# A two-layer sparse graph attention on one core: list and pack a pair of row tiles in one stream step, attend one step sooner

### What is the reference?

```python
def gat(h, adj, W, a_src, a_dst, heads):       # layer 0: 1 head of 128, layer 1: 4 heads of 32
    Wh = h @ W                                  # (8192,128) @ (128,128)
    e = leaky_relu(Wh.a_src + (Wh.a_dst).T, 0.2)
    e = where(adj > 0, e, -inf)                 # adj: 8192 x 8192 int32, about 5 ones in a row
    return softmax(e, axis=-1) @ Wh

h = relu(layernorm(x));  x = x + gat(h, adj, L0 weights, 1 head)
h = relu(layernorm(x));  x = x + gat(h, adj, L1 weights, 4 heads)
```

### Which lines change?

LAG goes from 4 to 3 and TABLE_LAG from 5 to 4. VectorE lists pair g-1 in the first half of step g and packs the same pair in the second half, where it packed pair g-2 before, and ScalarE and TensorE do note_lists, distances, spans and owner_info for g-1 in an order to match. Eleven of the twelve early passes move one step forward, so each of them still sees the same pairs; the one of step 31 stays.

```diff
--- before.py
+++ after.py
@@ -33,8 +33,8 @@
 L0_BUFS = 3
 EARLY_BUFS = 2
 TAIL_BUFS = 6
-LAG = 4
-TABLE_LAG = 5
+LAG = 3
+TABLE_LAG = 4
 SLOPE = 0.2
 EPS = 1e-5
 BIG = 1e30
@@ -53,10 +53,10 @@
 Pass = namedtuple("Pass", "step first tiles slot slots")
 
 OCT = 2 * QUAD
-STREAM_PASSES = [Pass(16, 0, OCT, 0, 1), Pass(17, OCT, OCT, 0, 1), Pass(19, 2 * OCT, OCT, 0, 1),
-                 Pass(22, 3 * OCT, OCT, 0, 1), Pass(24, 3 * OCT, OCT, 1, 1), Pass(25, 4 * OCT, OCT, 0, 1),
-                 Pass(26, 2 * OCT, OCT, 1, 1), Pass(27, 10 * QUAD, QUAD, 0, 2), Pass(28, OCT, OCT, 1, 1),
-                 Pass(29, 11 * QUAD, QUAD, 0, 2), Pass(30, 4 * OCT, OCT, 1, 1), Pass(31, 12 * QUAD, QUAD, 0, 2)]
+STREAM_PASSES = [Pass(15, 0, OCT, 0, 1), Pass(16, OCT, OCT, 0, 1), Pass(18, 2 * OCT, OCT, 0, 1),
+                 Pass(21, 3 * OCT, OCT, 0, 1), Pass(23, 3 * OCT, OCT, 1, 1), Pass(24, 4 * OCT, OCT, 0, 1),
+                 Pass(25, 2 * OCT, OCT, 1, 1), Pass(26, 10 * QUAD, QUAD, 0, 2), Pass(27, OCT, OCT, 1, 1),
+                 Pass(28, 11 * QUAD, QUAD, 0, 2), Pass(29, 4 * OCT, OCT, 1, 1), Pass(31, 12 * QUAD, QUAD, 0, 2)]
 
 
 class Count:
@@ -796,51 +796,45 @@
                 nc.scalar.activation(std[:, 0:2], mean_var[:, :, 1], ACT.Sqrt, bias=eps_col[:, 0:1])\
                     .then_inc(std_ready, 1)
 
-            def stream_step(g, b, steady, folding=True):
+            def stream_step(g, folding):
 
 
                 a = g - LAG
-                attending = steady or a >= 0
-                if steady or a >= 1:
-                    residual(0, a - 1, (b - 1) % 2)
-                if steady or g >= 2:
-                    distances(g - 2)
-                if steady or a >= 1:
+                if a >= 1:
+                    residual(0, a - 1, (a - 1) % 2)
                     deviations(a - 1)
-                    relu_pair(a - 1, a - 1, a + 1, not steady and a == 1)
-                if attending:
+                if a >= 0:
                     exps(0, a)
-                if g - 1 in at_step:
-                    early_exps(at_step[g - 1])
-                if steady or a >= 1:
-                    copy_ht(a - 1, not steady and a == 1)
+                if a >= 1:
+                    relu_pair(a - 1, a - 1, a + 1, a == 1)
+                    copy_ht(a - 1, a == 1)
                     copy_table(a - 1, a - 1)
                 if folding and g > 1:
-                    copy_code(g + 1, 1 - b % 2, 0, True)
-                if steady or g >= 2:
-                    store_picks(g - 2)
-                if attending:
-                    if steady or a >= 1:
+                    copy_code(g + 1, (g + 1) % 2, 0, True)
+                if a >= 0:
+                    if a >= 1:
                         act.wait_ge(sums_ready, a)
                     weigh(a)
                 note_lists(g - 1)
-                if attending:
+                if g - 1 in at_step:
+                    early_exps(at_step[g - 1])
+                distances(g - 1)
+                if a >= 0:
                     weigh_packed(a)
-                if steady or a >= 1:
+                store_picks(g - 1)
+                if a >= 1:
                     store_table(a - 1)
-                if steady or a + 1 >= 0:
+                if a + 1 >= 0:
                     act.wait_ge(picks_stored, a + 2)
-                    load_picks(a + 1, a + 1, (b + 1) % 2, steady or a + 1 >= 2)
+                    load_picks(a + 1, a + 1, (a + 1) % 2, a + 1 >= 2)
                 if folding:
-                    copy_code(g + 1, 1 - b % 2, 1, True)
+                    copy_code(g + 1, (g + 1) % 2, 1, True)
 
             act.wait_ge(empty_row_stored, 32)
             for g in range(1, NG):
-                stream_step(g, g % 2, False, g + 1 < NG)
-            residual(0, NG - LAG - 1, 1)
+                stream_step(g, g + 1 < NG)
+            residual(0, NG - LAG - 1, (NG - LAG - 1) % 2)
             early_exps(stream - 1)
-            distances(NG - 2)
-            store_picks(NG - 2)
             note_lists(NG - 1)
             distances(NG - 1)
             store_picks(NG - 1)
@@ -1056,41 +1050,40 @@
                     fold(n // (2 * QUARTERS), n % (2 * QUARTERS), n >= 2 * QUARTERS)
             pe.wait_ge(q_tab_ready, NQ)
 
-            def stream_step(g, b, steady, folding=True):
+            def stream_step(g, folding):
                 a = g - LAG
-                if folding and g > 1:
+                first = folding and g > 1
+                if first:
                     fold(g + 1, 0)
-                if steady or a >= 0:
-                    send_back(a, b, 1)
-                if folding and g > 1:
+                if a >= 0:
+                    send_back(a, a % 2, 1)
+                if first:
                     fold(g + 1, 1)
-                if steady or g >= 2:
-                    owner_info(g - 2)
-                if folding and g > 1:
                     fold(g + 1, 2)
-                if steady or a >= 1:
-                    turn(a - 1, not steady and a == 1)
-                if folding and g > 1:
+                if a >= 1:
+                    turn(a - 1, a == 1)
+                if first:
                     fold(g + 1, 3)
-                if steady or a >= 1:
-                    project(1, a - 1, not steady and a == 1)
+                if a >= 1:
+                    project(1, a - 1, a == 1)
+                if a >= 0:
+                    send_probs(a, a % 2, 1)
                 if folding:
                     fold(g + 1, 4)
+                spans(g - 1)
+                if folding:
                     fold(g + 1, 5)
-                if steady or a >= 0:
-                    send_probs(a, b, 1)
+                owner_info(g - 1)
                 if folding:
                     fold(g + 1, 6)
-                if steady or a >= 0:
+                if a >= 0:
                     sum_rows(0, a)
                 if folding:
                     fold(g + 1, 7)
-                spans(g - 1)
 
             for g in range(1, NG):
-                stream_step(g, g % 2, False, g + 1 < NG)
+                stream_step(g, g + 1 < NG)
             send_back(NG - LAG, (NG - LAG) % 2, 1)
-            owner_info(NG - 2)
             spans(NG - 1)
             owner_info(NG - 1)
             for a in range(NG - LAG, NG):
@@ -1766,125 +1759,100 @@
 
 
                 a, p = g - LAG, g % 2
-                listing, packing, attending, norming = g >= 1, g >= 2, a >= 0, a >= 1
-                lists, packs, norm = Listing(g - 1, 1 - p), Packing(g - 2), Norm(a - 1)
+                attending, norming = a >= 0, a >= 1
+                lists, packs, norm = Listing(g - 1, 1 - p), Packing(g - 1), Norm(a - 1)
                 summing = g - 1 in at_step
                 summed = Early(at_step[g - 1]) if summing else None
                 if attending:
                     put_back(0, a)
                     add_direct(a)
-                if listing:
-                    lists.split_first()
+                lists.split_first()
                 first_codes_of(g, p, 0)
-                if packing:
-                    packs.take_spans()
-                if listing:
-                    lists.rest_after(0)
-                if norming:
-                    norm.stats()
+                lists.rest_after(0)
                 first_found(g, p, 0)
                 if attending:
                     after = add_packed(0, a)
-                if listing:
-                    lists.split_rest(1)
+                lists.split_rest(1)
+                if norming:
+                    norm.stats()
+                if attending:
+                    after = leaky(0, a, after)
+                lists.rest_after(1)
+                drop_first(g, p, 0)
+                if attending:
+                    after = mask(0, a, after)
+                lists.split_rest(2)
+                if norming:
+                    norm.aggregate()
+                if attending:
+                    after = row_max(0, a, after)
+                lists.rest_after(2)
+                lists.keys_of_found()
+                if attending:
+                    minus_max(0, a, after)
+                other_codes_of(g, p, 0)
+                lists.note_left()
+                lists.candidates()
+                if norming:
+                    norm.invert_std()
+                lists.find_self()
+                other_found(g, p, 0)
+                lists.drop_self()
+                if norming:
+                    norm.shifts()
+                lists.first_keys()
+                if attending:
+                    after = row_total(0, a)
+                lists.early_keys()
+                if attending:
+                    after = invert(0, after)
+                lists.second_keys()
+                if attending:
+                    normalise(0, a, after)
+                lists.later_candidates()
                 if summing:
                     summed.add_rows()
                     summed.add_own()
```

(110 more changed lines are left out.)

### What does the profiler show before the change?

The page is one execution under the profiler, slowest core; times in us unless marked ns, Lnnn a source line. Parts: engine busy times, 40 slices in busy tenths (PEclk is TensorE's granted clock), DMA queues, the critical chain, the costliest instruction groups (busy, mean ns, idle before and its releaser), DMA issues.

```text
span 1154.7 us, 17647 instructions
## 1 busy us (share of the span) xinstructions
PE 849.0 (74%) x4400; PEld 619.5 (54%) x4400; DVE 712.1 (62%) x3443; ACT 594.0 (51%) x1746; POOL 654.2 (57%) x663
## 2 busy tenths in 40 slices
PE   2785797787877787787778778786345278888886
PEld 0452254455455454565455555455345278888786
DVE  7234457656764667657764777766623766666675
ACT  2772356766676667666666656765433122221221
POOL 1000543444345457574557777777776777777773
PEclk9886568888888878878887887876576586666777
DMA  9999999999999999999999999992122233333331
GB/s 297 417 340 368 408 400 402 405 382 399 407 386 399 386 399 401 393 388 372 408 405 389 382 377 386 402 347 46 40 46 60 43 72 71 69 72 72 72 77 45
DMA packets 86432, 324.21 MB, mean 281 GB/s; under 512 B 16862, under 2 KB 41793, under 8 KB 53568
## 3 DMA queue, kind: packets, MB, share of 16 engines
q1 hardware_dynamic: 49328, 277.65, 60.9%
q0 software_dynamic: 20544, 37.49, 12.6%
q10 hardware_dynamic: 16464, 7.98, 2.7%
HBM read 316.02 MB, written 12.85 MB: 285 GB/s over the span
## 4 chain that ended last, share of the span: by engine, by line
PE 24%; DMA 22%; POOL 20%; issue 12%; ACT 11%; DVE 8%; SPq 2%; ACTq 1%; POOLq 0%; DVEq 0%
DMA ring<-adj 21%; PE ps_code L1044 10%; POOL shared L575 8%; POOL ring L575 7%; PE ps_sum L974 3%; PE ps_sum L979 3%; POOL shared L542 2%; ACT shared L728 2%; POOL ring L561 1%; PE ps_sum L970 1%; ACT shared L665 1%; PE ps_h L934 1%; ACT code_sb L691 1%; ACT turned_dist L784 1%; PE ps_sum L976 1%
## 5 line engine op out<-in xcount | busy, mean ns | idle before, releaser
L542 POOL DMA_INDIRECT shared<-table,idx_all x320 | 320.6, 1002 | 374.2 <-DVE idx_all L1730 281.5
L1044 PE MATMUL ps_code<-ring,fold_w 128*128 128x512 fp8e5 x1024 | 346.3, 471 | 104.5 <-DMA ring<-adj 96.2
L1044 PEld LDWEIGHTS ps_code<-ring,fold_w 128*128 128x128 fp8e5 x1024 | 105.3, 115 | 244.1 <-issue 200.4
L561 POOL DMA_INDIRECT early_buf<-table,idx_all x96 | 107.2, 1117 | 34.5 <-issue 27.1
L1675 DVE COPY keys<-ps_h 128x2 f32<-128x2 f32 x32 | 5.1, 160 | 193.1 <-PE ps_h L1003 193.1
L575 POOL DMA_INDIRECT shared<-table,idx_all x100 | 99.7, 997 | 34.5 <-issue 34.5
L575 POOL DMA_INDIRECT ring<-table,idx_all x88 | 85.4, 970 | 26.8 <-issue 26.8
L705 ACT ACTIVATE pick<-shared 128x1024 f32<-128x1024 uint8 x64 | 67.1, 1048 | 62.1 <-PE ps_sum L979 62.1
L979 PE MATMUL ps_sum<-shared,pick 128*128 128x128 f32 x384 | 75.5, 330 | 26.1 <-ACT shared L738 26.1
L713 ACT ACTIVATE score<-score 128x34 f32<-128x34 f32 (+3 forms) x64 | 17.2, 269 | 148.0 <-DVE score L1311 147.7
L954 PEld LDWEIGHTS ps_move<-prob,pick 128*128 128x128 f32 x512 | 80.1, 232 | 24.5 <-DVE prob L1345 18.8
(11 more groups left out here) (224 smaller groups left out, 2003.3 us busy)
## 6 DMA issues: line engine op xcount, KB each, us to landing
ring<-adj SPq DMA_DIRECT2D x256, 1024.0 KB
shared<-table,idx_all POOLq DMA_INDIRECT x420, 2.6
table<-tab ACTq DMA_DIRECT2D x16, 264.0 KB, 15.1
out<-x_sb SPq DMA_DIRECT2D x32, 128.0 KB, 2.0
table<-tab ACTq DMA_DIRECT2D x27, 132.0 KB, 10.0
ring<-table,idx_all POOLq DMA_INDIRECT x124, 2.6
early_buf<-table,idx_all POOLq DMA_INDIRECT x96
table<-tab SPq DMA_DIRECT2D x5, 132.0 KB, 2.1
```

Source lines behind the costliest of these rows:

```text
L542: nc.gpsimd.indirect_dma_start(to, None, tables[0][0:N, :], bass.IndirectOffsetOnAxis(ap=idx_all[:, 2 * m + s, k:k + 1], axis=0), bounds_c ...
L561: nc.gpsimd.indirect_dma_start(early_rows(e)[:, k, t, :], None, tables[1][0:seen * 2 * P, :], bass.IndirectOffsetOnAxis(ap=idx_all[:, p.fi ...
L1044: done = nc.tensor.matmul(ps_code[:, s, :], fold_w[:, fold, :], ring8[:, slot, k, :, 0], start=(fold == 0), stop=(fold == FOLDS - 1))
```

### How long did it take before?

| | |
|---|---|
| time, median of 3 | 1159.72 us (1157.82 to 1163.98) |
| profiled execution | 1156.41 us, span 1154.7 us |
| busy share of the span | PE 74%, DVE 62%, POOL 57%, ACT 51% |
| stream of adj (queue q1) | slices 1 to 27 of 40, some 780 us, mostly at 370 to 410 GB/s |
| behind the stream | DMA at 40 to 80 GB/s |

### What did the forecast say?

Full DMA queues were to set an unchanged pace in the stream, and GpSimd's issues the time behind it. With the late part starting some 18 us sooner and otherwise unchanged, it forecast 1143 us, range 1134 to 1166.

### Faster or slower?

New time over old: 1.0805, so slower.

The changed kernel takes 1253.64 us (1250.53 to 1256.56) against 1161.85 us for the kernel before on the same chip: a ratio of 1.0805, with a 95% interval of 1.0766 to 1.0845. It is 8% slower. The profiled execution has a span of 1250.0 us, 95.3 us more than before.

The account below looks back on a forecast made before the run.

Parts of the forecast that it names:

- That the stream would keep its pace: While adj streams in, full DMA queues set the pace, some 21.5 us for a pair, and this stays.
- the room for the longer chain: In the stream, VectorE's 6.0 us a step of waiting for spans would hold the added listing, spans, distances and packing.
- The length of a step: In the stream of adj, the DMA queues take some 21.5 us for a pair.
- the strongest way to the other side: In the stream, a four-engine loop exceeds 21.5 us; 1 us a step costs 30 us, about 1172 us; slower: chance 0.16.
- The end of the kernel: Behind the stream, 16 fewer GpSimd issues save 21 us up to pair 31's gather; late part starts some 18 us sooner.
- The last gather of pair 31: In the last passes, it comes 32 issues of 1.30 us, or 42 us, behind their start near 805.
- its table had landed: Behind the last gather of pair 31, its table is stored 28.7 us later, as before.
- The start of the last passes: Behind the stream, it stays near 805 us, perhaps 2 us later because packing stands ahead of the store on ScalarE.
- The late gathers to the end: In the late part, 188 issues are unchanged, so the end moves with its start, some 18 us sooner.

### Why was the prediction wrong?

The main cause first: the change makes the steps of the stream (one for each pair of row tiles) 27.5 us long instead of 23.6, which is the greater part of the 110.1 us by which the last fold of adj starts later, and it does so by the order of work on ScalarE and TensorE. A list, its spans, its distances and its packing now follow each other within one step, through queues in which copy_table, weigh, a late turn and sum_rows stand in between. That closes a loop that is longer than the time in which the queues bring a pair of adj. Two runs show it. With the new order but the old lag the kernel took 1262.11 us, at least as slow as with the change (1253.64). With the new lag, list and packing still in one step, and other orders on these two engines it took 1155.87 us, a ratio of 0.9988 to the kernel before, and TensorE waited for adj again (78.2 us between 200 and 700 us, for 0 with the change).

- That the stream would keep its pace: wrong, and this is the step that failed. The prediction took VectorE's busy time (15 us a step) and its 6.0 us of wait for the spans as the room for the longer chain. But an engine's idle time isn't room for a chain that goes through VectorE, ScalarE and TensorE. The path from the keys to the next scores crossed the queues of all three, each worked off in order: note_lists alone started 5.0 us behind ready keys. With the change TensorE waited 4.1 us a step for turn and 1.9 us for the spans, and never for adj between 200 and 700 us. Before, this engine, which frees the buffers, had waited for adj 57.0 us in the same 500 us, or 2.7 us a step, far less than VectorE's 6.0 us.
- The length of a step, given as 21.5 us: it is 23.6 us in the kernel before. It is what the 8 MB of a pair take at 390 GB/s, but that is the rate of all transfers, and not all of them are adj. So a step could be 2.1 us longer than assumed before it cost anything, and was longer still.
- The prediction named this loop as the strongest way to the other side, priced it at 1 us a step and 1172 us, and gave a slower kernel a chance of 0.16. It had the mechanism, but as a rival to its forecast, and too small: it is 3.9 us a step and 1253.64 us, far above the range's end of 1166. The chain of one step was never added up from the timeline of the kernel before, though its pieces stand there.
- The end of the kernel: as forecast. From the first issue of the last passes to the late gathers it was to shrink by about 18 us, since the ten gathers of pair 29 leave that stretch; it went from 91.2 to 73.3 us, 17.9 us less. GpSimd's 56 issues at 1.30 us make 73 us. Ten issues fewer are 13 us of the gain, and GpSimd's wait just ahead of the late gathers, 4.35 us before and 0.30 us after, is another 4 us. The last gather of pair 31 (956.95 us) came 40.8 us behind the start of the last passes (916.20) where 42 had been forecast, and its table had landed (984.11) 27.2 us later, for 29. The start of the last passes came 24.2 us behind the last fold instead of 23.2, where 2 us more had been allowed. The late gathers to the end were to be unchanged, and took 260.5 us instead of 258.5.
- One step less of lag alone, at equal order, is worth what the two slow kernels differ by: 1262.11 against 1253.64 us, 8 us. It takes 16.6 us off between the last passes and the late gathers (89.9 to 73.3 us), but makes the stream 8.5 us longer, since the long steps begin sooner. The prediction had no term for the latter.

What each part of the order is worth is not simply additive. With note_lists alone ahead of weigh in the changed kernel it took 1234.27 us, where 1198 had been expected, since TensorE's wait moved from the spans to the pick maps. With turn alone behind the fourth fold it took 1231.23 us. And with 0.9 us of extra work put into the loop ahead of distances, where 1275 to 1285 had been expected, it took 1252.22 us: sum_rows ran at a higher granted clock and gave the time back. Which of the moves in the kernel of 1155.87 us are needed was not tried one by one.

### What carries over to other kernels?

When work is pulled into one step of a software pipeline, idle time of the engines says little; follow the chain once around, from engine to engine and past everything that stands ahead in each queue, and compare its length with the step. The signs of a loop that is too long were, in this case, that no engine is full, that the DMA share fell from 1.01 to 0.91, that all steps are of nearly the same length, and that the engine that frees the buffers waits on other engines and not on the data. A known delay put into a link can read as nothing even where the link is in the loop, so look at the timeline of such a run and not only at its time. Then change the order before giving up the dependence: work that frees buffers goes ahead of work that waits, and the link that another engine needs first goes ahead of work with slack.

### What did the runs show of the hardware?

TensorE's granted clock gave and took parts of a step. Between 400 and 600 us its mean was 0.81 before and 0.74 after. In one step of the kernel after, TensorE was idle for 4.16 us ahead of turn. The four products of the fold behind it (624.53) took 1.91 us, at the lower level (1.2 GHz), and the four of the next fold (627.89), with TensorE at work all the time between, took 1.06 us at the higher (2.4 GHz):

```profile
624.53:626.24 1.71, 1.71 (x5) 0.77 (x4) 1.59 (x8) 0.38 (x1) 1.41 (x2) 0.50 1.00 387
627.89:628.90 1.01, 1.01 (x6) 0.28 (x5) 0.83 (x4) 1.01 (x5) 0.92 (x1) 1.00 0.98 386
```

The Trainium skill's TensorE: Matmul & The Clock Gate, in the part on the clock gate, says that the throttled state is the default and activity releases it; these rows agree, with a granted clock of 0.50 behind the idle time and 1.00 behind the work.

Because of this the loop was elastic. With 0.9 us of work more in it, a step stayed at 27.5 us and the kernel took 1252.22 us, as sum_rows reached the higher level earlier: in one step it took 3.61 us instead of 4.36, and in the mean of 19 steps 3.79 instead of 4.45. A lower mean clock didn't slow the stream by itself: in the run with other orders on ScalarE and TensorE (1155.87 us) it was 0.71 between 400 and 600 us, lower than the 0.74 of the changed kernel, and the queues brought 388 GB/s, for 340.
